# The reciprocal of a duo's denominators, taken in two halves of columns

### What is the reference?

```python
dots = jnp.einsum('bhid,bhjd->bhij', q, k) * scale
dots = jnp.where(mask[None, None], dots, -jnp.inf)    # causal only
attn = jax.nn.softmax(dots, axis=-1)
out = jnp.einsum('bhij,bhjd->bhid', attn, v)
```

### What does the change do?

`settle` on VectorE becomes `shares`, which takes the reciprocal of 256 of the 512 columns. The first half stands where the whole one stood. The second stands at 6.61 of the window in a causal window, and at 4.01 in a latent one, in both behind the maxima of that window's score pack 2; the release of the bank and GpSimd's multiply, which waits for it, move behind the second half. In the last duo both halves stay together.

```diff
             across_put(n, late_den, "den", st, n)
-            across_put(n, late_den + 0.01, "settle", st, n)
+            if n + 1 < len(duos):
+                across_put(n, late_den + 0.01, "shares", st, n, 0)
+                second = 2 * span + (4.01 if duos[min(n + 2, len(duos) - 1)][0] is latent else 6.61)
+                across_put(n, second, "shares", st, n, 1)
+                across_put(n, second + 0.01, "settle", st, n)
+            else:
+                across_put(n, late_den + 0.01, "shares", st, n, 0)
+                across_put(n, late_den + 0.02, "shares", st, n, 1)
+                across_put(n, late_den + 0.03, "settle", st, n)
...
-                    def settle(n):
-                        if n >= 2:
-                            dve.wait_ge(duo_settled, n - 1)
-                        bk = drain(misc, ("den", n))
-                        dve.reciprocal(share[n % 2], bk[:, :]).then_inc(misc.free, 1)
+                    def shares(n, side):
+                        own = slice(2 * P * side, 2 * P * side + 2 * P)
+                        if side == 0:
+                            if n >= 2:
+                                dve.wait_ge(duo_settled, n - 1)
+                            drain(misc, ("den", n))
+                            dve.reciprocal(share[n % 2][:, own], misc.banks[0][:, own])
+                            return
+                        dve.reciprocal(share[n % 2][:, own], misc.banks[0][:, own]).then_inc(misc.free, 1)
```

More of the change, by code:

```diff
@@ L2105, in _ @@
                             duo_peaks(st, *k)
-                        elif what == "settle":
-                            settle(*k)
+                        elif what == "shares":
+                            shares(*k)
                         elif what == "end b":
```

### Where does the old version spend its time?

How to read it: one execution, slowest core, us unless ns; L and a number is a source line. 1 busy time by engine, 2 the same in 40 slices (tenths; PEclk the granted TensorE clock), 3 DMA queues, 4 the chain that set the end, 5 groups by cost and what they waited for, 6 DMA issues and landing times.

```text
span 2269.9 us, 33088 instructions
## 1 busy us (share of the span) xinstructions
PE 2002.9 (88%) x12772; PEld 849.1 (37%) x12772; DVE 1291.0 (57%) x2673; ACT 884.9 (39%) x1492; POOL 853.9 (38%) x1130
## 2 busy tenths in 40 slices
PE   7988767799999998979888987677999999989798
PEld 2223345444433333325523234453444333323255
DVE  5555584466767546535546456844666665465254
ACT  2544434243434443422125445342434344434221
POOL 3320231144446674650023202311444466656500
PEclk6889879899999999989959698798999999999899
DMA  3000000100001000000030000001000010000000
GB/s 111 1 1 1 1 1 1 45 1 1 1 1 56 1 1 1 1 1 1 10 112 1 1 1 1 1 1 45 1 1 1 1 56 1 1 1 1 1 1 10
DMA packets 24401, 27.03 MB, mean 12 GB/s; under 512 B 2885, under 2 KB 20398, under 8 KB 23726
## 3 DMA queue, kind: packets, MB, share of 16 engines
q1 hardware_dynamic: 24238, 24.83, 3.6%
HBM read 23.77 MB, written 1.05 MB: 11 GB/s over the span
## 4 chain that ended last, share of the span: by engine, by line
PE 31%; DVE 7%; issue 6%; POOL 3%; ACT 3%; POOLq 0%; DVEq 0%; ACTq 0%
PE psum L1354 5%; PE psum L1330 3%; PE psum L1305 3%; PE psum L1034 2%; PE psum L1243 1%; PE psum L1377 1%; PE psum L1292 1%; DVE hx L1886 1%; PE psum L1368 1%; PE psum L1282 1%; PE psum L1335 1%; DVE route L1950 1%; PE psum L1062 1%; PE psum L1283 1%; PE psum L971 1%
## 5 line engine op out<-in xcount | busy, mean ns | idle before, releaser
L1874 DVE TENSOR_REDUCE peaks<-psum 128x2 f32<-128x1024 f32 (+3 forms) x320 | 308.3, 973 | 270.9 <-PE psum L1305 182.3
L1530 ACT ACTIVATE arena<-psum 128x1024 f32<-128x1024 f32 (+2 forms) x288 | 281.0, 976 | 284.1 <-PE psum L1335 284.0
L1354 PE MATMUL psum<-arena,v_arena 128*64 128x512 f32 (+4 forms) x1280 | 297.0, 551 | 0.4
L1886 DVE RECIPROCAL hx<-psum 128x512 f32<-128x512 f32 x64 | 214.9, 3358 | 112.1 <-PE psum L1368 112.1
L2205 POOL TENSOR_TENSOR arena<-arena 128x512 f32<-128x512 f32 x192 | 239.3, 1267 | 55.1 <-ACT arena L1530 50.5
L1330 PE MATMUL psum<-qk 64*128 64x512 f16 (+4 forms) x1920 | 232.5, 348 | 15.0 <-DVE qk L1860 6.8
L2217 POOL TENSOR_TENSOR o_arena<-o_arena,hx 128x512 f32<-128x512 f32 x64 | 81.3, 1270 | 390.7 <-DVE hx L1886 390.7
L1819 DVE TENSOR_REDUCE peaks<-psum 128x4 f32<-128x616 f32 (+2 forms) x160 | 150.5, 947 | 131.4 <-PE psum L983 62.7
L1305 PE MATMUL psum<-qk 64*128 64x512 f16 (+4 forms) x2304 | 211.3, 303 | 8.9 <-DVE qk L1864 7.9
L2166 POOL TENSOR_SCALAR arena<-arena,rden 128x128 f32<-128x128 f32 (+1 forms) x160 | 84.0, 526 | 308.4 <-DVE rden L1912 308.2
L2140 POOL TENSOR_TENSOR rstd<-ve,neg_half 128x4 f32<-128x4 f32 x40 | 40.7, 1016 | 356.2 <-DVE ve L1730 349.1
(11 more groups left out here) (301 smaller groups left out, 3431.7 us busy)
## 6 DMA issues: line engine op xcount, KB each, us to landing
w_b<-in_w_e SPq DMA_DIRECT2D x4, 1024.0 KB, 7.2
w_b<-in_w_qkv SPq DMA_DIRECT2D x2, 1536.0 KB, 9.6
w_a<-in_w_kv SPq DMA_DIRECT2D x2, 1024.0 KB, 5.8
x_t<-in_x_t SPq DMA_DIRECT2D x4, 256.0 KB, 3.1
x<-in_x SPq DMA_DIRECT2D x4, 256.0 KB
w_a<-in_w_kvl SPq DMA_DIRECT2D x2, 512.0 KB, 4.5
w_b<-in_w_o SPq DMA_DIRECT2D x2, 512.0 KB, 10.5
w_a<-in_w_ql SPq DMA_DIRECT2D x2, 512.0 KB, 3.6
```

The source lines that it names most:

```text
L1354: mm = pe.matmul(sums_bank[64 * h:64 * h + 64, q0:q1], v_wide[0:rows_, k, P * p + 64 * h:P * p + 64 * h + 64], dense[n % 2][0:rows_, h, at ...
L1530: act.activation(dense[n % 2][0:rows_, :, c0:c1], psum[0:rows_, at:at + 2, 0:c1 - c0], ACT.Exp).then_inc(duo_exp, 1)
L1874: ins = dve.tensor_reduce(dst, src, AXX, ALU.max, negate=True)
L1886: dve.reciprocal(share[n % 2], bk[:, :]).then_inc(misc.free, 1)
```

### How long did it take before?

| what | value |
|---|---|
| time, median of three (lowest to highest) | 2259.71 us (2249.45 to 2271.25) |
| profiled execution, its time and span | 2271.45 us, 2269.9 us |
| busy in the span: PE, DVE, ACT, POOL | 88%, 57%, 39%, 38% |
| reciprocal of the denominators, DVE, 128x512 out of psum, 64 times | 214.9 us, 3358 ns each |
| multiply by it, POOL, 64 times | 81.3 us, 1270 ns each; idle just before it 390.7 us, all released by the reciprocal |
| 800 to 860 us, latent duos | PE busy 59.69 of 60 us, granted clock 1.00 |
| 560 to 620 us, causal duos | PE busy 59.45 of 60 us, granted clock 1.00 |
| 980 to 1040 us, end of the latent duos | PE busy 43.40 of 60 us, granted clock 0.80 |

### What happened to the run time?

Change in run time: +8.3%.

| | before | with the change |
|---|---|---|
| time, median | 2257.53 us | 2436.63 us (2435.49 to 2442.45) |
| span of the profiled execution | 2269.9 us | 2435.5 us |
| TensorE busy | 2002.9 us | 2052.9 us |
| VectorE, ScalarE, GpSimd busy | 1291.0, 884.9, 853.9 us | 1295.8, 888.8, 853.9 us |

The ratio is 1.0825, 95% interval 1.0774 to 1.0876: the kernel is slower by 8.3%, about 179 us.

A forecast was written before the change was run, and what follows sets the result against it. The prediction took TensorE to bound both stretches, with GpSimd's list, held by the late second half, adding time: 2260 + 123 (causal) + 25 (latent) + 15 (clock), about 2423 us, range 2385 to 2470 us.

The forecast's parts named there:

- The bound: Causal and latent duos: TensorE bounds both, busy 59.45 and 59.69 of 60 us; splitting VectorE's 3.36 us reciprocal saves next to nothing.
- The causal loop: Causal windows: crest to crest through second half and GpSimd's multiply takes 15.7 us, not 11.36; 28 times 4.4, 123 us.
- The clock: TensorE in the duos: idle gaps of 4 us may lower the granted clock; 15 us allowed.
- The latent windows: Latent duos: loop through GpSimd's list about 20.4 us against 19.46; up to 1 us more in some 30 windows, 25 us.
- The sum: Whole kernel: 2260 + 123 + 25 + 15, about 2423 us; slower by over 1% given chance 0.93.

### Why was the prediction right, and which of its terms were mis-sized?

The main cause of the 179 us is the order of GpSimd's list in the causal windows. The multiply by the reciprocals stands ahead of two sums and of the split of the maxima, for which TensorE waits ahead of its crest (the matmuls that transpose the split maxima). The change makes the multiply wait for the second half of the reciprocal, and so the split comes late, TensorE stands still for 4.42 us ahead of 12 of the 16 causal crests of a stage, and then runs at half its clock for some microseconds (granted clock 0.50 from 551.4 to 556.0 us, behind one such wait). With the change kept whole on VectorE and only GpSimd's multiply moved behind the split and the last sum, the kernel took 2276.9 us in place of 2436.6, so 160 of the 179 us go with that one place in the list.

- **The bound.** The forecast was that TensorE bounds these stretches, so that room on VectorE gains next to nothing there. That held: the gains that VectorE's room brought come to 3.0 us a stage (see below). Nor does taking the reciprocal in two parts cost anything that shows: with both halves at the old place the time was 2256.93 us (ratio 1.0007).
- **The causal loop.** The loop through the late half and GpSimd's list was put at 15.7 us where crests had followed each other in 11.36, or 123 us over 28 windows. With the gaps filled by matmuls whose result is thrown away, so that the clock stayed up, the windows that had been 11.2 to 11.4 us long took 15.56. In the changed kernel TensorE idles 115.3 us more in the causal parts of the two stages; in the kernel with the gaps filled these parts cost 117.5 us more than before, without the filling that met no gap. This term was right in mechanism and within a tenth in size.
- **The clock.** 15 us were allowed for a lower granted clock. This term was mis-sized, by a factor of nearly four: TensorE's busy time for the same matmuls grew by 58.5 us in the causal parts. Filling the gaps took 48 us off the time by the medians and 49.4 off the causal parts, 56.3 if the 6.9 us of filling that met no gap are left out. The mean granted clock was 0.86 in the causal windows, where it had been 1.00, and six 512-column matmuls took 1.46 us behind the wait in place of 0.82. The clock fell at each of the 13 longer waits for the split in a stage (2.9 to 4.4 us) and once more in the window with the output projection, and cost about 2 us a window on average, not 0.5. The Trainium skill (TensorE: Matmul & The Clock Gate, "HAM oscillation — how this bites in real kernels") describes a matmul loop that waits for DMA ahead of every piece of work and so starts each piece at the lower clock. Here the wait is for GpSimd, and the trace agrees, with 1.46 against 0.82 us.
- **The latent windows.** A loop through GpSimd's list of about 20.4 us was forecast (its stated terms add up to 20.26). It was right where it binds (20.36 from multiply to multiply), but it was charged to some 30 windows, 25 us in all. The latent part grew by 3.3 us a stage, 6.6 in all. The window that the sum was read from, 19.46 us, is among the shortest; 11 of 15 in a stage took 21 to 27 us before. The four short ones grew to between 20.1 and 20.4 us, 3.6 us together; of the long ones three grew, by 2.7 us together, five stayed as they were and three became shorter. With the latent windows alone changed the kernel took 2265.62 us, 10 us over before (2255.55 in the same round).
- **What came back.** In two latent windows of a stage, where a projection waits for VectorE to add up a layer's output, the shorter first half lets that sum end earlier: TensorE's wait there fell from 1.96 to 0.36 us and the window by 1.2. The first latent window took 26.36 us in place of 27.05; a wait of 0.51 us for VectorE's maxima is gone there. These 3.0 us a stage are what the freed VectorE brought, and they are already in the 3.3 us above.
- **The sum.** 123, 25 and 15 us were forecast for the causal loop, the latent windows and the clock; 115.3, 6.6 and 58.5 were measured, 180.4 together, beside the 179.1 us between the medians. The latent term was too large by 18 us and the clock's too small by 44, in opposite directions, so the nearness of the total (2423 forecast, 2436.63 measured) is partly luck.

That GpSimd works its list in order is the base of all this. The trace shows it: the inputs of the split were there at 545.14 us, and it began at 550.77, behind the multiply and the sums. The Trainium skill (TensorE: Matmul & The Clock Gate, "Architectural detail: the array is 16× 32×32, not 1× 128×128") says that GpSimd's queue is strictly first in, first out on each of the engine's cores. The kernel with the multiply moved agrees, with 160 us.

### What carries over to other kernels?

When an operation is split and its second part is put later to free one engine, look at who waits for that part, and at what stands behind the waiter in its own in-order list: here a multiply that was needed later than the work behind it held back a 0.5 us split that the busiest engine needed in every window. Move the consumer as far back as its own deadline allows before the producer is moved; here that alone gave back 160 of 179 us. And count a recurring idle gap of TensorE with the slower matmuls behind it: the gaps cost about 115 us, and the clock behind them about 58 more.

### What did the runs show of the hardware?

Matmuls whose result is thrown away made the kernel faster: 448 of them, 3.63 us for 16 in a gap, raised the mean granted clock of the causal parts from 0.86 to 0.99 and 1.00 in the two stages and took 48 us off, although in one window a stage they met no gap and cost 3.5 us. A reciprocal's time on VectorE went nearly all by columns here: 1.74 to 1.76 us for 256 out of psum, 3.358 us for 512, so two halves cost 0.14 us more by the means.
